# Biases of an MoE and attention block folded by DMA rows, and b2 brought into the down product by TensorE

**Profiler page.** One profiled execution on the slowest core, in us unless ns is written; L12 is line 12 of the kernel. 1 busy time (PEld: TensorE's weight loads), 2 busy tenths in 40 slices (PEclk: granted clock), 3 DMA queues, 4 the chain that ended last, 5 costly groups with the idle time before them and its releaser, 6 DMA issues.

```text
span 629.9 us, 12118 instructions
## 1 busy us (share of the span) xinstructions
PE 517.9 (82%) x3146; PEld 423.7 (67%) x3146; DVE 405.1 (64%) x1455; ACT 311.4 (49%) x734; POOL 303.2 (48%) x365
## 2 busy tenths in 40 slices
PE   5596759999988898879788978987888999998960
PEld 4333538888877777767677767776767787776750
DVE  7764355566546798576754679865766556666656
ACT  4235325655545566545344546754644555555520
POOL 5788077500007882345620488414555027777740
PEclk9999999999988999998888999988989999999995
DMA  8722213322324221012223332101123332222407
GB/s 273 221 61 86 49 52 108 93 59 60 96 69 99 73 62 27 27 49 73 82 74 99 82 86 63 35 19 51 52 70 87 103 82 72 73 77 74 114 27 200
DMA packets 71751, 51.31 MB, mean 81 GB/s; under 512 B 10191, under 2 KB 65398, under 8 KB 71690
## 3 DMA queue, kind: packets, MB, share of 16 engines
q1 hardware_dynamic: 63274, 33.50, 20.2%
q0 software_dynamic: 8416, 17.06, 9.2%
HBM read 25.95 MB, written 25.03 MB: 81 GB/s over the span
## 4 chain that ended last, share of the span: by engine, by line
PE 48%; DVE 20%; issue 10%; DMA 7%; ACT 6%; POOL 6%; SPq 3%; DVEq 0%; POOLq 0%; ACTq 0%
PE bank L776 7%; PE bank L766 7%; PE bank L777 6%; PE bank L758 4%; DVE X L1156 4%; PE bank L760 3%; PE bank L759 3%; DMA y_units<-expert_rows,result_i 3%; POOL y_units L454 3%; PE bank L697 3%; POOL expert_rows_by_token L462 2%; PE bank L666 2%; PE bank L751 2%; DMA slot_rows<-fill 2%; DVE hl L1126 2%
## 5 line engine op out<-in xcount | busy, mean ns | idle before, releaser
L1126 DVE TENSOR_TENSOR hl<-bank,hh 128x512 fp32r<-128x512 f32 x156 | 107.7, 690 | 122.8 <-ACT hh L559 119.2
L776 PE MATMUL bank<-W2p,hh 128*128 x624 | 170.6, 306 | 3.6 <-DVE yt L1136 3.1
L405 POOL DMA_INDIRECT slot_rows<-XN,slot_i x128 | 128.5, 1004 | 74.3 <-DVE slot_i L970 38.0
L777 PE MATMUL bank<-W2p,hl 128*128 x624 | 157.5, 285 | 0.0
L454 POOL DMA_INDIRECT y_units<-expert_rows,result_i x96 | 93.2, 971 | 128.7 <-DMA expert_rows<-yt 69.4
L776 PEld LDWEIGHTS bank<-W2p,hh 128*128 128x128 f32 x624 | 121.3, 194 | 15.3 <-issue 10.9
L555 ACT ACTIVATE hb<-bank 128x512 f32<-128x512 f32 x156 | 93.6, 600 | 71.8 <-PE bank L760 71.5
L777 PEld LDWEIGHTS bank<-W2p,hl 128*128 128x128 f32 x624 | 121.5, 195 | 0.0
L551 ACT ACTIVATE xh<-bank 128x128 fp32r<-128x128 f32 x156 | 43.3, 278 | 141.9 <-PE bank L751 141.9
L766 PE MATMUL bank<-ident,hb 128*128 128x128 f32 x624 | 99.0, 283 | 15.5 <-DVE hl L1126 11.2
L766 PEld LDWEIGHTS bank<-ident,hb 128*128 128x128 f32 x624 | 76.0, 145 | 45.5 <-issue 29.4
(11 more groups left out here) (186 smaller groups left out, 686.7 us busy)
## 6 DMA issues: line engine op xcount, KB each, us to landing
xg<-slot_rows SPq DMA_DIRECT2D x156, 66.0 KB, 1.9
expert_rows<-yt SPq DMA_DIRECT2D x117, 64.0 KB, 1.5
slot_rows<-fill SPq DMA_DIRECT2D x32, 66.0 KB, 1.8
X<-in_L_attn_x_dram SPq DMA_DIRECT2D x8, 256.0 KB, 4.8
W1p<-in_L_ffn_W_dram SPq DMA_DIRECT2D x2, 1024.0 KB, 9.3
slot_rows<-XN,slot_i POOLq DMA_INDIRECT x128, 2.7
out_dram<-X SPq DMA_DIRECT2D x16, 128.0 KB
y_units<-expert_rows_by_token SPq DMA_DIRECT2D x8, 256.0 KB, 5.4
```

The lines of the kernel that those rows point to most:

```text
L405: G.indirect_dma_start(out=xs[phase], out_offset=bass.IndirectOffsetOnAxis(ap=slot_i[:, layer, t, k:k + 1], axis=0), in_=rows, in_offset=N ...
L776: M.matmul(o, hh[:, n % 2, c * P:(c + 1) * P], wc, start=(c == 0), stop=False)
L777: last = M.matmul(o, hl[:, n % 2, c * P:(c + 1) * P], wc, start=False, stop=(c == FC - 1))
L1126: V.tensor_tensor(hl[:, n % 2, :], bank[2][:, :], hh[:, n % 2, :], ALU.subtract).then_inc(s_hl, 1)
```

**Old kernel.**

| what | value |
|---|---|
| time, median of 3 runs | 634.73 us (631.51 to 635.65) |
| the profiled execution, its time | 631.67 us |
| its span in the profile | 629.9 us |
| busy: PE, DVE, ACT, POOL | 517.9, 405.1, 311.4, 303.2 us |
| b2 added by VectorE (line 1130), 156 times | 44.1 us, mean 283 ns |
| chain that ended last, by engine | PE 48%, DVE 20%, ACT 6%, POOL 6% |
| granted TensorE clock, mean | 0.958 of full speed |

**Computes.**

```python
x = x + 0.5 * ffn(layernorm(x), router_w, router_b, W1, b1, W2, b2)
x = x + attn(layernorm(x), Wq, bq, Wd, bd, Wu, bu, Wo, bo)
x = x + 0.5 * ffn(layernorm(x), router_w, router_b, W1, b1, W2, b2)

def ffn(x, ...):                       # 8 experts, the top 2 of each token, F = 512
    logits = x @ router_w + router_b
    gates = softmax(top2(logits))
    # sum over a token's two experts e of
    #   gate_e * (relu(x @ W1[e] + b1[e]) @ W2[e] + b2[e])

def attn(x, ...):                      # linear attention, 16 heads of 8, kv through a rank of 32
    q = elu(x @ Wq + bq) + 1
    k, v = split((x @ Wd + bd) @ Wu + bu);  k = elu(k) + 1
    out = (q @ (k.T @ v)) / (q @ k.sum(tokens) + 1e-6)
    return out @ Wo + bo
```

**Change tried.** Before, W1, Wq, Wd and the router's weights are folded on TensorE: a product with `centre` (the identity with -1 in its last row's place) subtracts the last row, and a product with a unit row puts the bias in; ScalarE and VectorE take the result out of PSUM in high and low parts. After, the DMA writes the bias straight into the weight's last partition, a second DMA broadcasts the weight's last row to 127 partitions, and VectorE subtracts it in place; W1's parts are then split in SBUF, in two halves of four experts. The copies of W2's high parts come ahead of the normalising of groups 4 to 7 on ScalarE, those of W1 after groups 4 and 5. `b2`, before broadcast to all partitions and added by VectorE when it takes the down product's high part from PSUM, is kept on one partition in a high and a low part. A matmul of a row of ones with it (one row, 256 columns) now starts each down product, and ScalarE copies the high part.

```diff
--- before.py
+++ after.py
@@ -100,22 +100,17 @@
         X = sb("X", [P, T, D])
         XN = sb("XN", [P, T, DW])
         W1p, W2p = sb("W1p", [P, E, 2, F], f32r), sb("W2p", [P, E * FC, 2, D], f32r)
-        b2_all = sb("b2_all", [P, E * D])
-        rw_raw, rw = sb("rw_raw", [P, E]), sb("rw", [P, E])
-        rb_row = sb("rb_row", [1, E])
-        wq_raw, wq = sb("wq_raw", [P, D]), sb("wq", [P, D])
-        bq_row = sb("bq_row", [1, D])
-        wd_raw, bd_row = sb("wd_raw", [P, R]), sb("bd_row", [1, R])
+        b2_hl = sb("b2_hl", [1, E, 2, D], f32r)
+        rw, rw_last = sb("rw", [P, E]), sb("rw_last", [P, E])
+        wq, wq_last = sb("wq", [P, D]), sb("wq_last", [P, D])
+        wd, wd_last = sb("wd", [P, R]), sb("wd_last", [P, R])
         wdT = sb("wdT", [R + 1, P])
         wu_raw = sb("wu_raw", [R + 1, 2 * D])
         wkv = sb("wkv", [P, 2, D])
         wo = sb("wo", [P, D])
         bo_row, bo_hl = sb("bo_row", [1, D]), sb("bo_hl", [1, 2, PT, D], f32r)
 
-        ident, centre = sb("ident", [P, P]), sb("centre", [P, P])
-        e_last = sb("e_last", [1, P])
-        b1_h, b1_l = sb("b1_h", [E, F], f32r), sb("b1_l", [E, F], f32r)
-        last_of = sb("last_of", [E, E, P], f32r)
+        ident = sb("ident", [P, P])
         ones_r, ones_f = sb("ones_r", [1, P], f32r), sb("ones_f", [1, P])
         ones_bf, below = sb("ones_bf", [P, P], bf16), sb("below", [P, P], bf16)
         iota_s, iota_row = sb("iota_s", [P, SH]), sb("iota_row", [P, SH])
...
@@ -268,26 +263,31 @@
                 t0 = g * GT
                 sp.dma_start(X[:, t0:t0 + GT, :], x_rows[t0 * P:(t0 + GT) * P, :].rearrange("(t p) d -> p t d", p=P)).then_inc(s_x[g], 16)
 
+            def with_bias(dst, last, w, bias, signal):
+
+                sp.dma_start(dst[0:LAST, :], w[0:LAST, :]).then_inc(signal, 16)
+                sp.dma_start(dst[LAST:P, :], bias.rearrange("(a n) -> a n", a=1)).then_inc(signal, 16)
+                sp.dma_start(last[0:LAST, :], w[LAST:P, :].rearrange("a n -> (a n)").partition_broadcast(LAST)).then_inc(signal, 16)
+
             load_x(0)
-            sp.dma_start(rw_raw[:, :], router_w[:, :]).then_inc(s_rw, 16)
-            sp.dma_start(rb_row[:, :], router_b.rearrange("(a n) -> a n", a=1)).then_inc(s_rw, 16)
+            with_bias(rw, rw_last, router_w, router_b, s_rw)
             for g in range(1, GROUPS):
                 load_x(g)
             for c in range(2):
-                sp.dma_start(W1p[:, c * E // 2:(c + 1) * E // 2, 1, :].bitcast(fp32),
-                             W1[c * E // 2:(c + 1) * E // 2, :, :].rearrange("e p f -> p e f")).then_inc(s_wraw[c], 16)
-                if c == 0:
-                    sp.dma_start(b1_raw[:, :], b1[:, :]).then_inc(s_b1, 16)
-            for dst, src in ((wq_raw[:, :], Wq[:, :]), (wd_raw[:, :], Wd[:, :]), (wu_raw[0:R, :], Wu[:, :]),
-                             (wu_raw[R:R + 1, :], bu.rearrange("(a n) -> a n", a=1)), (wo[:, :], Wo[:, :]),
-                             (bo_row[:, :], bo.rearrange("(a n) -> a n", a=1)), (bq_row[:, :], bq.rearrange("(a n) -> a n", a=1)),
-                             (bd_row[:, :], bd.rearrange("(a n) -> a n", a=1))):
+                e = slice(c * E // 2, (c + 1) * E // 2)
+                sp.dma_start(W1p[0:LAST, e, 1, :].bitcast(fp32), W1[e, 0:LAST, :].rearrange("e p f -> p e f")).then_inc(s_wraw[c], 16)
+                sp.dma_start(W1p[LAST:P, e, 1, :].bitcast(fp32), b1[e, :].unsqueeze(0)).then_inc(s_wraw[c], 16)
+                sp.dma_start(w1_last[0:LAST, e, :], W1[e, LAST, :].partition_broadcast(LAST)).then_inc(s_wraw[c], 16)
+            with_bias(wq, wq_last, Wq, bq, s_w)
+            with_bias(wd, wd_last, Wd, bd, s_w)
+            for dst, src in ((wu_raw[0:R, :], Wu[:, :]), (wu_raw[R:R + 1, :], bu.rearrange("(a n) -> a n", a=1)), (wo[:, :], Wo[:, :]),
+                             (bo_row[:, :], bo.rearrange("(a n) -> a n", a=1))):
                 sp.dma_start(dst, src).then_inc(s_w, 16)
             for c in range(2, 4):
                 e0, e1 = (c - 2) * E // 2, (c - 1) * E // 2
                 sp.dma_start(W2p[:, e0 * FC:e1 * FC, 1, :].bitcast(fp32),
                              W2[e0:e1, :, :].rearrange("e (c p) d -> p (e c) d", p=P)).then_inc(s_wraw[c], 16)
-            sp.dma_start(b2_all[:, :], b2.rearrange("e f -> (e f)").partition_broadcast(P)).then_inc(s_b2, 16)
+            sp.dma_start(b2_hl[:, :, 1, :].bitcast(fp32), b2.unsqueeze(0)).then_inc(s_b2, 16)
 
             def fill_ends(phase):
 
...
@@ -362,11 +362,6 @@
             G.affine_select(out=ident[:, :], in_=ident[:, :], compare_op=ALU.not_equal, fill=1.0, base=0,
                             pattern=[[-1, P]], channel_multiplier=1).then_inc(s_ident, 1)
             po.wait_ge(s_ident, 1)
-
-            G.affine_select(out=centre[:, :], in_=ident[:, :], compare_op=ALU.not_equal, fill=-1.0, base=-LAST,
-                            pattern=[[0, P]], channel_multiplier=1).then_inc(s_cz, 1)
-            po.wait_ge(s_cz, 5)
-            G.memset(centre[:, LAST:P], 0.0).then_inc(s_ident, 1)
             G.affine_select(out=onward[:, :, :], in_=onward[:, :, :], compare_op=ALU.is_gt, fill=0.0, base=0,
                             pattern=[[0, MOST], [1, E]], channel_multiplier=0).then_inc(s_ident, 1)
...
@@ -501,9 +496,10 @@
                 wait(act, s_lg0, q - 1)
                 A_.activation(xT0[:, q % 2, :], bank[q % 2][:, :], ACT.Copy).then_inc(s_xT0, 1)
 
-            def w1_high(e):
-                act.wait_ge(s_wp, e + 1)
-                A_.activation(W1p[:, e, 0, :], bank[4 + e % 4][:, :], ACT.Copy).then_inc(s_wh, 1)
+            def w1_high(c):
+                act.wait_ge(s_wc, c + 1)
+                e = slice(c * E // 2, (c + 1) * E // 2)
+                A_.activation(W1p[:, e, 0, :], W1p[:, e, 1, :].bitcast(fp32), ACT.Copy).then_inc(s_wh, 1)
 
             def w2_high(c):
                 act.wait_ge(s_wraw[2 + c], 16)
@@ -515,8 +511,6 @@
                 l, t = half // 2, slice(half % 2 * TH, (half % 2 + 1) * TH)
                 A_.activation(ex[:, l, t], dm[:, l, t], ACT.Exp).then_inc(s_ex, 1)
 
-            act.wait_ge(s_fw, 1)
-            A_.activation(rw[:, :], bank[4][:, 0:E], ACT.Copy).then_inc(s_fr, 1)
             first_normalise(0, (0, 2))
             first_copy_xT(0)
             first_normalise(1, range(GT))
@@ -525,24 +519,25 @@
             first_copy_xT(2)
             first_normalise(3, range(GT))
             first_copy_xT(3)
-            act.wait_ge(s_b1, 16)
-            A_.activation(b1_h[:, :], b1_raw[:, :], ACT.Copy).then_inc(s_b1s, 1)
-            for e in range(4):
-                w1_high(e)
             w2_high(0)
-            for e in range(4, E):
-                w1_high(e)
             w2_high(1)
-            for q in range(HG, GROUPS):
+            first_normalise(4, range(GT))
+            first_copy_xT(4)
+            w1_high(0)
+            first_normalise(5, range(GT))
+            first_copy_xT(5)
+            w1_high(1)
+            for q in range(6, GROUPS):
                 first_normalise(q, range(GT))
                 first_copy_xT(q)
 
+            act.wait_ge(s_fw, 1)
+            A_.activation(wdT[0:R, :], bank[6][0:R, 0:P], ACT.Copy).then_inc(s_fr, 1)
             act.wait_ge(s_fw, 2)
-            A_.activation(wq[:, :], bank[5][:, 0:D], ACT.Copy).then_inc(s_fr, 1)
-            A_.activation(wdT[0:R, :], bank[6][0:R, 0:P], ACT.Copy).then_inc(s_fr, 1)
-            act.wait_ge(s_fw, 3)
             A_.activation(wkv[:, :, :].rearrange("p s (h d) -> p s h d", d=HD),
                           bank[7][:, 0:2 * D].rearrange("p (h s d) -> p s h d", s=2, d=HD), ACT.Copy).then_inc(s_fr, 1)
+            act.wait_ge(s_b2, 16)
+            A_.activation(b2_hl[:, :, 0, :], b2_hl[:, :, 1, :].bitcast(fp32), ACT.Copy).then_inc(s_b2h, 1)
             gates(0)
             gates(1)
 
@@ -557,6 +552,11 @@
             def h_high(n):
                 act.wait_ge(s_hT, n + 1)
                 A_.activation(hh[:, n % 2, :], bank[2][:, :], ACT.Copy).then_inc(s_hh, 1)
+
+            def y_first(n):
+                act.wait_ge(s_dn, n + 1)
+                wait(act, s_y, n - 1)
+                A_.activation(y_high[:, n % 2, :], bank[4][:, 0:D], ACT.Copy).then_inc(s_yh, 1)
 
             def normalise_a(u):
                 N = norm["a"]
@@ -618,6 +618,8 @@
             for s in range(SLOTS_ALL):
                 for n in tile_at(s, 3):
                     h_high(n)
+                for n in tile_at(s, 4):
+                    y_first(n)
                 for u in unit_at(s, COPY_R):
                     copy_xT("r", u)
                 for u in unit_at(s, COPY_A):
...
@@ -660,7 +662,7 @@
                 pe.wait_ge(s_xT0, q + 1)
                 wait(pe, s_slot, g - 1)
                 if q == 0:
-                    pe.wait_ge(s_fr, 1)
+                    pe.wait_ge(s_dvc, 2)
                 for j in range(GT):
                     i = q * GT + j - GROUP[g][1]
```

(130 more changed lines are left out.)

**Estimate beforehand.** The prediction took GpSimd's rstd to bound the preparation, TensorE the tiles alone and GpSimd's gathers the last stage. Its terms, -12 + 9 + 1 + 1 = -1 us, gave 634 us, 8 times in 10 between 622 and 647.

**Effect.** Change in run time: +27.7%.

The changed kernel took 809.98 us (median of 4 runs, 809.59 to 811.22) against 635.06 us (median of 4 runs): a ratio of 1.277, 95% interval 1.273 to 1.281. In the profiled executions the span grew by 178.5 us, from 629.9 to 808.4 us.

The account below looks back on a forecast made before the run.

Parts of the forecast that it names:

- Some 1.6 MB of further loads push the landing of W2 to about 33 us: Preparation: W2's copies now come first on ScalarE, so W2 must have landed, estimated at about 33 us.
- The release of the last four token groups by GpSimd: Preparation: GpSimd's rstd, behind sixteen scatters, ready at 39.7 us; normalising starts near 40 us, 16 us sooner.
- 12 us were forecast: Before the first expert tile: normalising 16 us sooner, W1 copies giving back about 3.5 us; first tile about 12 us earlier.
- The matmul that adds b2: Every tile's down product: one more matmul of 256 columns, some 0.12 us; 8 to 10 us over some 70 tiles alone.
- the like one: The like bias matmul, taken to need 0.21 us for 512 columns; basis for 0.12 us at 256 columns.
- In the last stage the chain runs over GpSimd's gathers, so those tiles pay little, 1 us together: Last stage: TensorE 45.3 of 50 us busy, chain over GpSimd's gathers; the added matmuls cost 1 us together.
- the terms of the sum for it: First tile to the end: +9 us for tiles alone, +1 us for the last stage, +1 us for the attention stretches.
- ScalarE's copy costs 1 us in the attention stretches: Attention stretches: VectorE loses 0.28 us a tile, ScalarE takes the copy and waits for the down product; 1 us lost.
- the slower end of 652 us: ScalarE's copy delays the attention chain 0.3 us in some 60 slots, 18 us; slower by over 1% given 0.28.
- the prediction's way to a faster end: Attention stretches: VectorE's relief pays there and the time falls to 624 us; faster by over 1% given 0.32.

**Why the prediction was wrong.**

The prediction gave 634 us and a range of 622 to 647 us; the kernel took 809.98 us against 635.06 us before. The main cause of the loss is that each new transfer of 127 rows ran on a single DMA engine: 25 GB/s and a DMA share of 0.07, where the kernel before, with loads of 128 rows, moved 286 GB/s in its first 25 us at a share of 0.94. Four such transfers of 1 MB (the two halves of W1 and two broadcasts of its last rows), issued one behind the other, took 166 us, and W2, behind them in the queue, landed at 203 us. With every transfer of 127 rows made as two, of 112 and of 15 rows, and nothing else changed, the kernel took 652.6 us instead of 810.0 us, and the first expert tile started at 72.5 us instead of 234.2 us. With the weight rows alone made as two, the two broadcasts still cost their 40 us each, and it took 733.5 us.

The Trainium skill has this rule on its page "DMA: Bandwidth & Descriptors", in the section "Why a DMA increments its semaphore by 16 and not by 1": a DMA uses the largest number of engines, up to 16, that divides the slowest dimension of both sides, so 127 partitions use one. The trace agrees: the share was 0.07, about one engine of 16, at 25 GB/s.

Point by point:

- **Some 1.6 MB of further loads push the landing of W2 to about 33 us: this step failed, and it decides the result.** W2 landed at 203 us. The 33 us hold only if the new bytes move at about the rate of the loads that were already there; their shape was not looked at: in 127 rows they moved at 25 GB/s, about an eleventh of the 286 GB/s, and everything queued behind waited too. The amount was a little low as well: 1.6 MB is what the queue carries more in all (35.13 against 33.50 MB), but about 2.2 MB of broadcasts stand ahead of W2, as the broadcast of b2 that went, 0.5 MB, had stood behind it. With the transfers made as two, on all engines, W2's second half landed at 39.6 us.
- **The release of the last four token groups by GpSimd: not what happened in the changed kernel; seen once the transfers ran on all engines.** The prediction had GpSimd's rstd release them, ready near 40 us. In the changed kernel W2's copies on ScalarE, which come ahead of their normalising and waited for W2, released them at 205 us. With the transfers made as two, the chain runs over GpSimd's scatters and the rstd and shift (the factor and the offset of the norm) behind them; the shift was ready at 43.2 us, against 39.7 us before, and normalising began at 43.6 us. Of these 3.5 us some 2.5 are the last two of the sixteen scatters, which took 2.56 and 1.89 us in place of 0.96 us while the weights were still landing. The first tile came 8.9 us earlier than in the kernel before (72.5 against 81.4 us), where 12 us were forecast.
- **The matmul that adds b2 (a row of ones times one row of 256 columns) takes some 0.12 us, since the like one takes 0.21 us for 512 columns: this step failed.** The like one, the output bias' matmul of one row (L853), has 256 columns, as its row in the trace of the kernel before says:

```profile
L853 PE MATMUL bank<-bo_hl,ones_r x32: 270/381/578, 221.8 to 447.9; 1*128 1x256 f32 x32
```

  So the chain's 0.43 us for two of them had said 0.21 us for this very size, when two of a kind follow each other; halving it was a misreading. In the tile, among matmuls of 128 rows, the cost was higher still: a tile went from 2.27 to 2.69 us, 0.42 us more, as the bias matmul and the one behind it each took 0.31 us. With the transfers made as two and b2's parts in all 128 partitions, the same product over 128 rows took 0.12 us, a tile 2.31 us, and the kernel 621.6 us instead of 652.6 us with the single row. So 0.12 us is right for a form that the prediction did not have, and comes there from the misread row: luck. The page "TensorE: Matmul & The Clock Gate" of the Trainium skill says in the table of "Why this matters for your kernels" that a single matmul with a contraction of 32 takes as long as one of 128. No run here has 32 rows; a single row between matmuls of 128 rows took 0.31 us in place of 0.12 us.
- **In the last stage the chain runs over GpSimd's gathers, so those tiles pay little, 1 us together: the direction was right, the size was not.** At 2.69 us a tile TensorE became the bound there, busy 50.00 of 50 us from 700 to 750 us. From the first to the last transpose of this phase's 39 tiles it took 98.4 us before and 104.3 us after, some 6 us more; most of the 0.42 us a tile was hidden by the old wait. The whole stretch from the first tile to the end grew by 25.7 us, where the terms of the sum for it came to 11 us.
- **ScalarE's copy costs 1 us in the attention stretches, and the slower end of 652 us over it: no such cost was seen.** With the transfers made as two, the copy on ScalarE and the bias matmul over 128 rows the kernel took 621.6 us; with b2 back on VectorE, and no bias matmul, 624.0 us. Their ratios to the kernel before, 0.983 (0.976 to 0.990) and 0.982 (0.973 to 0.991), can't be told apart. In the one profile of each, the two phases with attention took 318 us with the copy on ScalarE, 327 us with b2 on VectorE and 325 us in the kernel before; that points to the relief of VectorE, which was the prediction's way to a faster end, but does not show it. That the kernel with the split transfers alone took 652.6 us, the time of the slower end, is chance: there the single row cost the time, as the 31 us show that the product over 128 rows gave back with the same copy on ScalarE.

So the rest of the change, the folding by DMA and VectorE with the new order of ScalarE's copies, does save time here: with split transfers and b2 left on VectorE the kernel is 1.8% faster (0.9 to 2.7%). What lost 27.7% was the shape of the transfers, and next to it the single row of the bias matmul.

What of the single row makes two matmuls slow was not taken apart. The trace of the changed kernel shows that the weight load of the bias matmul starts with its matmul (both at 257.04 us), and so does the next one's (257.35 us), where later loads of 128 rows start 0.11 us ahead of their matmuls, under their neighbours (257.46 for 257.57 us). That is a reading of the trace, and the run over 128 rows agrees with it (the load behind the bias matmul at 121.60 us, its matmul at 121.72 us); whether 2, 16 or 32 rows would do as well was not tried.

**What to carry to other kernels.**

Before pricing a transfer by its bytes, look at its row count: here one partition kept out of 128 brought the DMA from a share of 0.94 to 0.07, about one engine, and a split into 112 and 15 rows gave the rate back (214 GB/s from 25 to 50 us). A long issue time in a DMA queue belonged here to the transfer ahead of it, not to the line that it is shown at: the 8 KB of bias rows took 38.91 us to issue behind 127 rows, and 0.75 us behind the same rows split. A matmul of one row wasn't a cheap matmul in this stream of 128-row ones; spread its operand over all partitions, or leave the addition where it was.

**What the runs showed that was not expected.**

- A transfer of 127 rows held the whole queue: issues of about 40 us stood behind each, and the small loads behind them, 64 KB of Wq among them, waited as well (its issue took 41.79 us).
- Rows of 2 KB went at 25 GB/s on one engine, whether they were different rows or the same row read 127 times: some 40 us for a MB in both cases.
- One row in place of 128 in the bias matmul cost 0.38 us a tile (2.69 against 2.31 us), 31 us over the kernel, though the number of columns and of matmuls was the same.
